# A transformer block with window attention and nine experts: another order of GpSimd's work within a step

**Profile.** One profiled execution on the slowest core, in us unless ns is written; L12 is line 12 of the kernel. 1 busy time (PEld: TensorE's weight loads), 2 busy tenths in 40 slices (PEclk: granted clock), 3 DMA queues, 4 the chain that ended last, 5 costly groups with the idle time before them and its releaser, 6 DMA issues.

```text
span 335.4 us, 9701 instructions
## 1 busy us (share of the span) xinstructions
PE 287.8 (86%) x3586; PEld 247.6 (74%) x3586; DVE 247.1 (74%) x541; ACT 190.2 (57%) x418; POOL 149.3 (45%) x208
## 2 busy tenths in 40 slices
PE   4986999899997988898998787999999999974393
PEld 4754777677676766666888687999999999961291
DVE  2748799999999889997454488898989888430242
ACT  2444687777776777686565394445555464521233
POOL 3275678888877998989334400000000000077300
PEclk9997699999999999995799999799999999995576
DMA  5513443333424333333011322222222221122124
GB/s 126 167 35 65 134 142 114 101 96 108 119 85 118 100 112 100 104 106 111 19 34 49 136 69 47 48 58 78 75 73 69 72 68 42 37 69 74 53 64 118
DMA packets 38528, 28.48 MB, mean 85 GB/s; under 512 B 17303, under 2 KB 37658, under 8 KB 38483
## 3 DMA queue, kind: packets, MB, share of 16 engines
q1 hardware_dynamic: 36451, 23.89, 25.6%
q0 software_dynamic: 1536, 3.67, 3.4%
q10 hardware_dynamic: 496, 0.31, 0.4%
HBM read 16.62 MB, written 7.33 MB: 71 GB/s over the span
## 4 chain that ended last, share of the span: by engine, by line
PE 58%; DVE 16%; issue 7%; ACT 7%; another core or an unknown queue 6%; POOL 3%; DMA 1%; DVEq 0%; ACTq 0%; POOLq 0%
PE p_s L1615 9%; PE p_t L1615 8%; PE p_qk L1644 8%; PE p_v L1644 6%; PE p_qk L1102 6%; PE p_v L1115 4%; DVE sc L875 3%; PE p_x L1184 3%; PE p_t L1142 2%; DVE kc L854 2%; DVE hp L1529 2%; PE p_n L1176 2%; ACT hf L1407 1%; ACT q L663 1%
## 5 line engine op out<-in xcount | busy, mean ns | idle before, releaser
L1529 DVE TENSOR_TENSOR hp<-hf,hp 128x384 f16<-128x384 f32 x78 | 43.0, 557 | 43.4 <-ACT hf L1407 33.9
L1358 POOL DMA_INDIRECT w1d<-sorted_outputs,row x16 | 15.4, 964 | 108.0 <-DMA sorted_outputs<-yo 103.5
L1404 ACT ACTIVATE hp<-p_t 128x384 f16<-128x384 f32 x38 | 18.7, 493 | 49.7 <-PE p_t L1615 29.4
L1404 ACT ACTIVATE hp<-p_s 128x384 f16<-128x384 f32 x40 | 19.8, 495 | 28.2 <-PE p_s L1615 28.2
L1102 PE MATMUL p_qk<-xnT,wT 96*128 96x128 f32 x192 | 26.2, 289 | 0.0
L1644 PE MATMUL p_qk<-w2s,hp 128*128 128x192 f16 x162 | 18.4, 260 | 8.9 <-issue 7.3
L1615 PE MATMUL p_t<-tokT,w1d 128*128 128x128 f16 (+1 forms) x360 | 23.5, 225 | 2.5 <-DVE w1d L1516 2.5
L545 POOL TENSOR_SCALAR rstd<-mv 128x1 f32<-128x1 f32 x32 | 8.3, 258 | 39.0 <-DVE mv L844 28.3
L1102 PEld LDWEIGHTS p_qk<-xnT,wT 96*128 96x128 f32 x192 | 24.0, 200 | 0.5 <-issue 0.2
L1615 PEld LDWEIGHTS p_t<-tokT,w1d 128*128 128x128 f16 (+1 forms) x360 | 22.2, 101 | 2.7 <-issue 2.7
L1516 DVE COPY w1d<-w1s 128x3072 f16 x23 | 21.9, 954 | 1.3 <-issue 1.3
(11 more groups left out here) (216 smaller groups left out, 772.0 us busy)
## 6 DMA issues: line engine op xcount, KB each, us to landing
w2stage<-in_L_ffn_W_dram SPq DMA_DIRECT2D x18, 288.0 KB, 3.1
w1stage<-in_L_ffn_W_dram SPq DMA_DIRECT2D x18, 192.0 KB
w1stage<-in_L_ffn_W_dram SPq DMA_DIRECT2D x36, 96.0 KB
sorted_outputs<-yo SPq DMA_DIRECT2D x23, 96.0 KB, 1.6
xin<-in_x_dram SPq DMA_DIRECT2D x8, 192.0 KB, 3.3
out_dram<-outc SPq DMA_DIRECT2D x8, 192.0 KB, 2.1
sorted_tokens<-void SPq DMA_DIRECT2D x9, 128.0 KB
w1s<-w1s SPq DMA_DIRECT2D x9, 96.0 KB
```

The source lines that it names most:

```text
L1358: pool.indirect_dma_start(out=sel[:, t % GB, :], out_offset=None, in_=ys, in_offset=bass.IndirectOffsetOnAxis(ap=row[:, t:t + 1], axis=0)) ...
L1404: act.activation(hp[:, n % 2, 0, HF * h:HF * h + HF, :], p_h[n % 2][h][:, 0:HF * T].rearrange("p (f t) -> p f t", f=HF), ACT.Gelu, scale=1 ...
L1529: dve.tensor_tensor(hp[:, n % 2, 1, HF * h:HF * h + HF, :], hf[:, n % 2, h, :].rearrange("p (f t) -> p f t", f=HF), hp[:, n % 2, 0, HF * h ...
```

**Timings so far.**

- median of 3 runs (all): 336.83 us (335.87 to 336.87)
- profiled execution: time, span: 337.12 us, 335.4 us
- busy share of the span: PE, DVE, ACT, POOL: 86%, 74%, 57%, 45%
- mean granted clock of TensorE: 0.926
- POOL busy, 30 to 105 us; 105 to 160 us: 59.51 of 75 us; 48.43 of 55 us
- DVE busy, 30 to 105 us; 105 to 160 us: 69.63 of 75 us; 48.63 of 55 us
- a deviation on POOL: L545, then L547, means: 258 ns, 571 ns
- `xh_low` on POOL L561, scatter L586, means in 60 to 160 us: 587 ns, 1124 ns
- `xh` on DVE L922, mean: 733 ns

**Computes.**

```python
x = x + conv(_ln_c(x), Wq, Wk, Wv, Wo_w, Wo_b, rel_pos_bias, rel_coords)   # attention in 8x8 windows, 12 heads
t = _to_tokens(x)                                                       # 2048 tokens of 192 channels
t = t + ffn(_ln_t(t), Ws, bs, W1, b1, W2, b2)
x = _from_tokens(t, x)

def conv(xw, ...):            # per window of 64 positions and head
    attn = einsum('ld,md->lm', q, k) / SCALE + bias
    p = softmax(attn)
    return (p @ v) @ Wo_w.T + Wo_b

def ffn(xt, ...):             # 9 experts of 192 -> 768 -> 192
    route_prob = softmax(xt @ Ws + bs)
    p, routes = max(route_prob), argmax(route_prob)
    out_e = gelu(xt @ W1[e] + b1[e]) @ W2[e] + b2[e]
    # common = expert 0, sel = the routed expert
    return where(routes == 0, common, p * sel + (1 - p) * common)
```

**Modification.** POOL's program gets another order: the softmax shift comes first, then the deviation of the first layer norm, a wait (for the first twelve tiles) until DVE has written `xn`, the scatter, and then the two quarters of weights around the second layer norm's stages. The order of the quarters, which ACT and POOL share, goes from W1, W2 to W2, W1 in each step.

```diff
-        POOL_PROGRAM = (("rstd_1", 0), ("softmax_shift", 3), ("split", 0), ("rstd_2", 5), ("xh_low", 6),
-                        ("split", 0), ("scatter", 3 * GROUP))
+        POOL_PROGRAM = (("softmax_shift", 3), ("rstd_1", 0), ("after_normed", 0), ("scatter", 3 * GROUP), ("split", 0),
+                        ("rstd_2", 5), ("xh_low", 6), ("split", 0))
...
-                        split(quarter // 4, (0, 2, 1, 3)[quarter % 4])
+                        split(quarter // 4, (2, 0, 3, 1)[quarter % 4])
...
+            def after_normed(t):
+
+                if t < 3 * GROUP:
+                    pool.wait_ge(xn_ready, t + 1)
+
...
-                stages(step, POOL_PROGRAM, (rstd_1, softmax_shift, rstd_2, xh_low, scatter), split_low)
+                stages(step, POOL_PROGRAM, (rstd_1, softmax_shift, after_normed, rstd_2, xh_low, scatter), split_low)
```

**Predicted.** Stage 1 was taken as bounded by a once-per-step loop through all engines; nine steps gaining 0.3 to 0.4 us each, about 3 us, gave 333.7 us, range 329.5 to 338.5.

**Outcome.** The edit cost 0.56% of the run time.

The changed kernel takes 340.34 us (median of 42 runs, 336.95 to 344.65); the kernel before, run beside it, takes 337.87 us. The ratio is 1.0056 with a 95% interval of 1.0033 to 1.0080: about 1.9 us slower. A forecast of 333.7 us, faster, stands against it.

What follows compares the result with a forecast made beforehand.

Steps and rivals of the forecast that it cites:

- DVE gains some 0.65 us on xn and 0.35 on xh: Stage 1, twelve tiles: DVE's xn and xh no longer overlap POOL's shift or splits; only 0.59 us lies on the path.
- The 0.59 us: Stage 1: DVE, still busy with xn, started on the keys 0.59 us after its input was there; to be regained.
- The shift starts as soon as the row maxima are there, in what was idle time: POOL's softmax shift in stage 1 moves to idle time, and the splits begin when xn is done.
- From step 12 I expect next to nothing: Stage 1 from step 12: the scatter, about 1.1 us, fills POOL's step as before, so next to no gain.
- The step goes from 8.1 to 7.8: Stage 1: each of nine steps gains 0.3 to 0.4 us, about 3 us in all; 7.6 us a step at best.
- the ring: New loop: xn, W2 split, second deviation, xh_low, W1 split, shift, first deviation, xn; 7.4 us, with gaps about 7.8.
- way to slower: The new ring, waiting for ACT's W1, limits at 8.4 us a step: nine steps lose 0.3 each, about 339.5 us; slower 0.22.

**Why the prediction was wrong.**

The forecast was 333.7 us, faster by 1%; the kernel became 0.56% slower (interval 0.33 to 0.80%). The main cause is the early softmax shift on POOL, which in the step after an expert choice (DVE's small operations that pick the experts of four tiles) starts while DVE is still choosing. With the shift held until the choice was done, twice in the whole kernel and nothing else changed, the time fell to 0.9902 of the time before (0.9872 to 0.9932), 1.5% under the changed kernel. That this is near the forecast's own gain (333.7 against 336.83 us, 0.9907) is luck: the step from one query copy to the next still took 8.16 us there, not 7.8, and where that kernel gains on the one before was not taken apart.

**"DVE gains some 0.65 us on xn and 0.35 on xh": right.** `xn` went from a median of 1.07 us to 0.42, and `xh` from a mean of 0.80 us between 60 and 125 us to 0.42. The 0.59 us that DVE lost behind the query copy came back too: in steps 7 to 9 the keys start 0.12 us after it.

**"The shift starts as soon as the row maxima are there, in what was idle time": this is the step that failed.** It was idle time of POOL, not of DVE. Behind the row maxima DVE runs the expert choice at the end of steps 10 and 14, five small operations of 0.2 us each, which the forecast does not mention. In the kernel before they ran after POOL's W2 split was over, beside an idle POOL or the scatter. Now three of them meet the two pieces of the W1 split and the shift, and take 0.71, 0.95 and 1.29 us in step 14. The collision was moved from `xn` to the choice, and there it stands ahead of everything DVE does in the next step.

The Trainium skill, SBUF — State Buffer, section Who interferes with whom, says that a DVE instruction with two SBUF inputs contends with a GpSimd instruction that reads SBUF, and that the one issued second is blocked until the first has finished. The trace agrees: the three operations end 0.05 to 0.06 us after POOL's instruction, and the reduction, with one input, keeps its 0.19 us. The `xh` that waited for a scatter and a W2 split, told at the end, does not follow this order.

**"From step 12 I expect next to nothing": wrong, and in the traces most of the loss lies there.** The delay of the choice in step 14 put `xh` just behind the start of the scatter. It waited through the scatter and the W2 split, 2.06 us instead of 0.42; PE paused 1.72 us, and the granted clock fell to 0.85 and 0.63 from 130 to 150 us. With the shift held only in step 15, an execution that was the same to 0.02 us before it had a clock of 1.00 in both stretches (it fell to 0.71 from 150 to 160 us) and ended 5.9 us earlier. That execution was the shortest of twelve; by the timings this one hold was worth 1.2% (ratio to before 0.9931 instead of 1.0056). The other hold, after step 10's choice, is worth about 1.1 us by the traces: from tile 10's `xn` to tile 11's it was 9.64 us in the changed kernel and 8.55 with both shifts held.

**"The step goes from 8.1 to 7.8": wrong by the ring's length.** Of the ring that the forecast drew, the part from the W1 split over the shift and the deviation to `xn` is there. Yet its sum of 7.8 us was of POOL's work and `xn` alone and had half a microsecond of waiting for ACT only as a possibility. ACT scales and rounds W1 only after the query copy, the transposed copy, the exponentials and the high halves. Over two steps the chain from query copy to query copy is 16.32 us, 8.16 a step, where the kernel before had 8.14. With W1's quarter of the weights ahead of W2's again, the ring fell off the path and the step took 7.84 us. The whole kernel then took 0.9999 of the time before (0.9969 to 1.0030), but that order also shortened the choice (0.20, 0.20 and 0.41 us in step 14), so the ring's share of the loss is not separated. So the 0.3 us a step did not come in steps 7 to 9. The forecast's way to slower named this wait, but at 8.4 us a step: mis-sized, and not the way in which the time was lost.

**Not in the forecast: the start, and a gain.** The wait for `xn` also stands in steps 0 and 1, where nothing was to be protected, and moved the zeroing of W1's rows from 20.02 to 23.58 us; tile 2's `xn` came 1.71 us later (of this 0.77 us was there before the zeroing). That the wait did this was not tested alone. From there to tile 10 the changed kernel's execution was 2.5 us quicker, but not by its order alone. From tile 3 to tile 4 it took 6.49 us where the kernel before took 7.73, at a granted clock of 0.83 and 0.50 between 30 and 40 us. The changed kernel with its wait for `xn` extended to all 16 tiles runs the same program there and took 7.94 us, at 0.53.

What stays open is how the 1.2% of the second hold divide between the longer choice, the `xh` behind the scatter and the lower clock: all profiled executions show such a fall of the clock somewhere between 100 and 170 us, the kernel before too (0.63 from 150 to 160 us), and no run here takes it away alone. The fall does not come with every pause of PE: with that longer wait for `xn`, PE stood still for 1.43 us ahead of 104.7 us and the clock was 0.78 from 100 to 110 us; in the changed kernel the same pause of 1.43 us, ahead of 103.6 us, left it at 1.00.

**What to carry to other kernels.**

When work of GpSimd is moved to another place, list what VectorE runs beside that place in every step, the rare ones too: an operation of 36 columns can cost as much as what is left of the POOL instruction it meets. In a software pipeline with an uneven step, a rule that holds in most steps (start at once) may need one exception, and the exception can decide the outcome: here 0.64 us of idle POOL against 1.2% of the time. A new order makes new rings; sum each of them through every engine that it passes, not only through the engine whose order changed.

**What the runs showed of the hardware.**

The price of such a collision is set by what is left of the other engine's instruction, not by the operation's size: the same 128x36 comparison took 0.20 us alone, 0.73 us beside what was left of a W1 split, 1.29 us beside most of a shift. A 128x9 comparison with a column of scalars, one tensor input only, took 0.22 us alone and 1.27 us beside the shift. The Trainium skill, VectorE: DVE Perf Modes, section What auto-detection actually checks, says that an operation with one source takes a mode with both ports when source and destination lie in SBUF and their outermost dimensions are both even or equal. That fits the 1.27 us, but no run here varied the dimensions.

Having started first was not enough for `xh`: it started 0.59 us into the scatter's 1.10 us, and the W2 split that POOL started after the scatter still ran ahead of it, so that it ended after both (2.06 us instead of 0.42; 2.41 and 2.06 us where four comparisons of 128x9 stood in place of the choice's last one). Whether the scatter itself held it stays open: in the kernel before, three operations of the choice with two inputs each ran beside a scatter (130.90 to 132.00 us) and kept their 0.20 us.
